# Projecting two chunks while the text rows arrive, S4 positions one chunk later, and an output stage in half tiles

### What does this kernel compute?

```python
h = s4d_kernel(log_dt, x, B, inv_A_real, A_imag, 1024)   # 4 x 128 rows of 1024
h = concatenate([h, txt], axis=1)                        # 640 rows of 1024
xn = layernorm(h)
u, gate = split(xn @ W_in.T, 2)                          # 2048 channels each
u = silu(causal_conv4(u) + conv_b)
dt, Bm, Cm = split(u @ Wx.T, [64, 80])                   # each through rmsnorm
delta = softplus(dt @ Wdt.T + dt_bias)
# state = exp(delta * A) * state + (delta * u) * Bm ; y = sum(state * Cm), 16 states a channel
h = h + ((y + u * D) * silu(gate)) @ W_out.T
x2 = layernorm(h)
q = x2 @ Wq.T; scores = q @ keys.T; gates = softmax of the 16 best of 64
h = h + ((x2 @ A_w.T) * gates) @ B_w.T * 2
```

### What does the change do?

It has these parts. In the front, the first two chunks (TOGETHER) are projected tile by tile as the text rows are normalized, where before only chunk 0 was; VectorE normalizes each tile before it takes the statistics of the next; the weights of chunk 0 are issued from ScalarE's queue, and the others wait for the second tile of rows; 12 products of the identity (WAKE_PRODUCTS) go ahead on TensorE; ScalarE evicts the two chunks halfway through the magnitudes. The S4 positions move from behind chunks 6 and 9 to behind 7 and 10, with the root, transpose and copy of the S4 tile and the Wx products one chunk later too. GpSimd adds 896 of the 1024 residual columns before its broadcasts and the other 128 after. In the output stage, statistics, normalized rows, transposes, evictions and router products go by halves of 512 columns, the first transposes come ahead of the third tile's last chunks, and the third tile's gated transposes stand between the two halves of the second tile's last product.

```diff
--- before.py
+++ after.py
@@ -60,12 +60,12 @@
 FULL_SLOTS, WARM_SLOTS = "full", "warm"
-S4_AFTER = (6, 9)
-WX_TEXT = {12: range(0, 6), 13: (6, 7), 14: (8, 9), 15: (10, 11)}
+S4_AFTER = (7, 10)
+WX_TEXT = {13: range(0, 6), 14: (6, 7), 15: range(8, 12)}
 WX_LATE = {0: (12, 13), 2: (14, 15)}
 WX_BEHIND = 5
-SILU_TEXT = {11: (0, 1, 2), 12: (3, 4), 13: (5,), 14: (6,)}
-S4_ROOT_AFTER, S4_TRANSPOSE_AFTER, S4_COPY_AFTER = 10, 12, 13
+SILU_TEXT = {12: (0, 1, 2), 13: (3, 4), 14: (5,), 15: (6,)}
+S4_ROOT_AFTER, S4_TRANSPOSE_AFTER, S4_COPY_AFTER = 11, 13, 14
 MS_EARLY_AT, SQUARES_EARLY_AT, ROOTS_EARLY_AT, RMS_EARLY_BEFORE, BC_EARLY_AFTER = 4, 2, 4, 6, 11
@@ -83,6 +83,7 @@
 RING_W = 3
+WAKE_PRODUCTS, TOGETHER = 12, 2
 W_PLACE = RING_W * KC * P + TXT_TILES * L + DC * RBC
@@ -233,16 +234,16 @@
             sp.dma_start(ident[:], a["ident"]).then_inc(id_ld, DMA)
-            sp.wait_ge(rows_ld[0], DMA)
+            sp.wait_ge(rows_ld[1], DMA)
...
-            for j in range(RING_W):
+            for j in range(1, RING_W):
                 load_wu(j)
-            for dst, src in ((flags[:], "flags"), (conv_w[:], "conv_w"), (conv_b[:], "conv_b"), (w_x, "w_x"),
+            for dst, src in ((flags[:], "flags"), (conv_w[:], "conv_w"), (conv_b[:], "conv_b"),
                              (keep["a_par"][:], "A"), (keep["dt_bias"][:], "dt_bias"), (keep["d_par"][:], "D"), (rms_w[:], "rms_w"), (warm_live[:], "warm_live"),
@@ -260,6 +261,8 @@
                 load_wu(j)
+                if j == RING_W + 1:
+                    sp.dma_start(w_x, a["w_x"]).then_inc(cst_ld, DMA)
                 if j == DC + RING_W:
@@ -308,6 +311,9 @@
                 for v in range(NV):
+                    if v == NV // 2:
+                        for c in range(TOGETHER):
+                            early_u(c)
                     last = act.activation(mag[:, :, v], small["zr"][:], ACT.Exp, scale=float(S4_STEPS[v]))
@@ -318,18 +324,21 @@
                 act.dma_start(rows[:, t], a["rows"][HS + P * t:HS + P * t + P, :]).then_inc(rows_ld[t], DMA)
+                if t == 1:
+                    act.dma_start(w_u[:, 0], a["w_u"][0]).then_inc(wu_ld[0], DMA)
             act.dma_start(s4_in[:], a["s4_in"]).then_inc(s4_ld, DMA)
...
                 root(i)
-                if i:
-                    transposed(i - 1)
-                if i == 1:
+                if i < 2:
+                    transposed(i)
+                if i == 2:
                     act.wait_ge(s4_ld, DMA * S4_LOADS)
...
                     act.activation(small["dt"][:], ldt, ACT.Exp).then_inc(ac, 1)
-            transposed(TXT_TILES - 1)
+            for i in range(2, TXT_TILES):
+                transposed(i)
             magnitudes()
@@ -361,7 +370,8 @@
             for c in range(DC):
-                early_u(c)
+                if c >= TOGETHER:
+                    early_u(c)
                 if c < 2:
@@ -420,6 +430,13 @@
+            def residual(cols):
+
+                link(pool.tensor_scalar(s4_rows[:, cols], s4_rows[:, cols], flags[:, 0:1], 1.0, ALU.mult, ALU.mult))
+                link(pool.tensor_tensor(s4_rows[:, cols], s4_rows[:, cols], xs[:, cols], ALU.add))
+
+            pool.wait_ge(res_ld, DMA)
+            residual(slice(P, L))
             pool.wait_ge(st_ld, DMA * 2 * STAGES)
@@ -427,9 +444,8 @@
-            pool.wait_ge(res_ld, DMA)
-            link(pool.tensor_scalar(s4_rows[:], s4_rows[:], flags[:, 0:1], 1.0, ALU.mult, ALU.mult))
-            link(pool.tensor_tensor(s4_rows[:], s4_rows[:], xs[:], ALU.add))
+
+            residual(slice(0, P))
@@ -462,12 +478,9 @@
-            dve.wait_ge(rows_ld[0], DMA)
-            moments(0)
             for i in range(TXT_TILES):
-                if i + 1 < TXT_TILES:
-                    dve.wait_ge(rows_ld[i + 1], DMA)
-                    moments(i + 1)
+                dve.wait_ge(rows_ld[i], DMA)
+                moments(i)
                 normalize(i)
@@ -652,14 +665,17 @@
+            for _ in range(WAKE_PRODUCTS):
+                pe.matmul(u_ps[1][:, 0:P], ident[:], ident[:], start=True, stop=True)
             norm_transpose(0)
             for i in range(TXT_TILES):
-                if i + 1 < TXT_TILES:
-                    norm_transpose(i + 1)
                 pe.wait_ge(ln_cp, i + 1)
                 cols = slice(P * i, P * i + P)
-                project(0, u_ps[0][:, cols], xnT[:, :, cols], i == TXT_TILES - 1)
-            for c in range(1, DC):
+                for c in range(TOGETHER):
+                    project(c, u_ps[c][:, cols], xnT[:, :, cols], i == TXT_TILES - 1)
+                    if c == 0 and i + 1 < TXT_TILES:
+                        norm_transpose(i + 1)
+            for c in range(TOGETHER, DC):
                 need(pe, u_early, c - 1)
@@ -1209,9 +1225,11 @@
                 n = sizes[i]
-                act.wait_ge(xt_mm, i + 1)
                 need(act, z_mm, i - 1)
-                act.copy(xnT[:, i % 2, :, 0:n], flat(i).rearrange("p (k t) -> p k t", t=P)[:, :, 0:n]).then_inc(xt_cp, 1)
+                for x in range(2):
+                    ks = slice(KC // 2 * x, KC // 2 * x + KC // 2)
+                    act.wait_ge(xt_mm, 2 * i + x + 1)
+                    act.copy(xnT[:, i % 2, ks, 0:n], flat(i).rearrange("p (k t) -> p k t", t=P)[:, ks, 0:n]).then_inc(xt_cp, 1)
@@ -1265,13 +1283,12 @@
                 n = sizes[i]
-                dve.wait_ge(o_mm, 2 * i + 2)
-                if i:
-                    dve.wait_ge(h2_part[i], 2)
                 for x in range(2):
                     cols = slice(512 * x, 512 * x + 512)
+                    dve.wait_ge(o_mm, 2 * i + (x + 1 if i < TILES - 1 else 2))
+                    if i:
+                        dve.wait_ge(h2_part[i], x + 1)
                     dve.tensor_tensor(h[0:n, i, cols], h[0:n, i, cols] if i else s4_rows[:, cols], out_half(i, x), ALU.add).then_inc(h2_ok, 1)
-                for x in range(2):
                     dve.wait_ge(h2_ok, 2 * i + x + 1)
@@ -1281,9 +1298,11 @@
                 newton_step(dve, mv[0:n, i, 1:2], mv[0:n, i, 3:4], mv[0:n, i, 2:3], LN_EPS, o_newton, 4 * i)
-                need(dve, xt_mm, i - 1)
-                dve.tensor_scalar(xn[0:n, i % 2], h[0:n, i], mv[0:n, i, 0:1], mv[0:n, i, 3:4],
-                                  ALU.subtract, ALU.mult).then_inc(xn_ok, 1)
+                need(dve, xt_mm, 2 * (i - 1))
+                for x in range(2):
+                    cols = slice(512 * x, 512 * x + 512)
+                    dve.tensor_scalar(xn[0:n, i % 2, cols], h[0:n, i, cols], mv[0:n, i, 0:1], mv[0:n, i, 3:4],
+                                      ALU.subtract, ALU.mult).then_inc(xn_ok, 1)
@@ -1343,13 +1362,15 @@
-            def products(i, terms, done):
+            def products(i, terms, done, between=None):
...
                 for x, at in order:
+                    if between is not None and (x, at) == (1, 0):
+                        gated(between)
                     lhs, rhs = terms[at]
@@ -1361,15 +1382,17 @@
                 n = sizes[i]
-                pe.wait_ge(xn_ok, i + 1)
-                for m in range(KC):
-                    mm = pe.transpose(flat(i)[:, P * m:P * m + n], xn[0:n, i % 2, P * m:P * m + P], ident[0:n, 0:n])
-                mm.then_inc(xt_mm, 1)
+                for x in range(2):
+                    pe.wait_ge(xn_ok, 2 * i + x + 1)
+                    for m in range(KC // 2 * x, KC // 2 * x + KC // 2):
+                        mm = pe.transpose(flat(i)[:, P * m:P * m + n], xn[0:n, i % 2, P * m:P * m + P], ident[0:n, 0:n])
+                    mm.then_inc(xt_mm, 1)
...
                 n = sizes[i]
-                pe.wait_ge(xt_cp, i + 1)
                 for m in range(KC):
+                    if m % (KC // 2) == 0:
+                        pe.wait_ge(xt_cp, 2 * i + m // (KC // 2) + 1)
                     mm = pe.matmul(flat(i)[0:RD, 0:n], w_q[:, m, :], xnT[:, i % 2, m, 0:n], start=(m == 0), stop=(m == KC - 1))
@@ -1395,13 +1418,14 @@
-            def up(i):
+            def up(i, between=None):
                 pe.wait_ge(zt_cp, i + 1)
-                products(i, [(zgT[:, i % 2, m, 0:sizes[i]], w_b[:, m, :]) for m in range(MC)], f_mm)
-
-            for i in range(TILES):
-                last_chunks(i)
+                products(i, [(zgT[:, i % 2, m, 0:sizes[i]], w_b[:, m, :]) for m in range(MC)], f_mm, between)
+
+            last_chunks(0)
+            last_chunks(1)
             features(0)
+            last_chunks(2)
             pe.wait_ge(q_ld, DMA * 2)
@@ -1419,8 +1443,7 @@
             down(2)
-            up(1)
-            gated(2)
+            up(1, 2)
             up(2)
```

### Where does the old version spend its time?

The page is one execution under the profiler, slowest core; times in us unless marked ns, Lnnn a source line. Parts: engine busy times, 40 slices in busy tenths (PEclk is TensorE's granted clock), DMA queues, the critical chain, the costliest instruction groups (busy, mean ns, idle before and its releaser), DMA issues. The chain is left out here.

```text
span 707.2 us, 8357 instructions; the slowest of 8 cores (698.3 to 707.2 us)
## 1 busy us (share of the span) xinstructions
PE 594.1 (84%) x2234; PEld 328.7 (46%) x2234; DVE 611.6 (86%) x1187; ACT 416.7 (59%) x1008; POOL 411.7 (58%) x188
## 2 busy tenths in 40 slices
PE   2999989999866777587697898898888679999897
PEld 2744444468643434344353544454454345454543
DVE  5999999348857999999999999999999999996722
ACT  2750103125247787877878888888888778761200
POOL 0080000000519989879879889989989989861100
PEclk9999999999976898988989999999999999999999
DMA  8221322147736008100100010201003300004401
GB/s 248 85 86 59 91 75 80 55 141 216 197 74 163 32 0 239 33 0 32 33 0 32 31 62 31 87 7 33 32 0 107 106 0 32 0 1 125 163 30 45
DMA packets 25624, 50.66 MB, mean 72 GB/s; under 512 B 5136, under 2 KB 13608, under 8 KB 25192
## 3 DMA queue, kind: packets, MB, share of 16 engines
q1 hardware_dynamic: 24856, 47.54, 22.1%
q10 hardware_dynamic: 720, 2.58, 1.3%
HBM read 48.18 MB, written 1.92 MB: 71 GB/s over the span
## 5 line engine op out<-in xcount | busy, mean ns | idle before, releaser
L972 POOL TENSOR_TENSOR drive<-du,raw_bc 128x1280 f32<-128x1280 f32 (+1 forms) x97 | 263.4, 2732 | 33.7 <-DVE pair L1010 21.3
L1010 DVE TENSOR_TENSOR_SCAN pair<-pair,drive 128x642 f32<-128x642 f32 x96 | 143.8, 1498 | 0.4 <-issue 0.4
L1140 PE MATMUL y_ps<-s4T,ident 128*128 128x320 f32 x256 | 89.9, 476 | 46.3 <-DVE s4T L1016 46.1
L884 ACT ACTIVATE pair<-span,a_par 128x320 f32<-128x320 f32 x256 | 124.9, 518 | 0.0
L625 PE MATMUL u_ps<-xnT,w_place 128*128 128x512 f32 (+1 forms) x304 | 113.9, 534 | 1.1 <-ACT raw_bc L296 1.0
L1140 PE MATMUL y_ps<-prod,ident 128*128 128x320 f32 x256 | 89.8, 476 | 22.7 <-DVE prod L1016 22.7
L875 ACT ACTIVATE warm_decay<-span,a_par 128x320 f32<-128x320 f32 x128 | 66.8, 522 | 45.7 <-DVE warm_decay L1004 45.6
L1140 PEld LDWEIGHTS y_ps<-s4T,ident 128*128 128x128 f32 x256 | 48.7, 204 | 92.4 <-DVE s4T L1016 73.8
L1082 PE MATMUL dt_ps<-xnT,w_g_sb 128*128 128x320 f32 x256 | 85.9, 446 | 0.0
L625 PEld LDWEIGHTS u_ps<-xnT,w_place 128*128 128x128 f32 x304 | 54.2, 198 | 57.5 <-issue 54.0
L972 POOL TENSOR_TENSOR w_place<-du,raw_bc 128x1280 f32<-128x1280 f32 x32 | 78.5, 2454 | 3.4 <-DVE pair L1010 3.1
(11 more groups left out here) (252 smaller groups left out, 877.6 us busy)
## 6 DMA issues: line engine op xcount, KB each, us to landing
w_place<-in_w_u SPq DMA_DIRECT2D x32, 512.0 KB, 4.0
w_g_sb<-in_w_g SPq DMA_DIRECT2D x16, 512.0 KB, 3.4
w_place<-in_w_out SPq DMA_DIRECT2D x4, 1280.0 KB, 9.3
w_place<-in_w_out SPq DMA_DIRECT2D x3, 1024.0 KB, 5.3
w_place<-in_rows ACTq DMA_DIRECT2D x4, 512.0 KB, 8.6
w_a_sb<-in_w_a SPq DMA_DIRECT2D x1, 2048.0 KB, 12.9
w_b_sb<-in_w_b SPq DMA_DIRECT2D x1, 2048.0 KB, 17.7
raw_bc<-bc_scr SPq DMA_DIRECT2D x8, 186.0 KB, 6.1
```

The lines of the kernel that those rows point to most:

```text
L884: act.activation(by_state(p)[:, x, 1:], span[:, c % 2, step], ACT.Exp, scale=a_par[:, k:k + 1]).then_inc(fexp_ok, 1)
L972: pool.tensor_tensor(to, steps_u, rows, ALU.mult).then_inc(drive_ok, many)
L1010: dve.tensor_tensor_scan(states[p % 2], states[p % 2], drive[p % RING_U][:, 1], 0.0, ALU.mult, ALU.add).then_inc(scan_ok, 1)
L1140: mm = pe.matmul(y_ps, ident[:], prod[p % RING_C][:, x], start=False, stop=(n == N - 1 and x == PAIR - 1))
```

### How long did it take before?

| what | value |
|---|---|
| time, median of 3 runs | 708.78 us (705.58 to 716.85) |
| the profiled execution, time and span of its slowest core | 709.04 us, 707.2 us |
| busy: PE, DVE, ACT, POOL | 84%, 86%, 59%, 58% |
| chain that ended last, as the page gives it | 644.28 to the end: PE 7%, DVE 1% of the span |
| last product of the front on PE, first of the scan | starts 198.55 us, 204.93 us |
| GpSimd's idle time ahead of its first broadcast (page, L427) | 125.5 us, to 177.34 us |

### What was expected?

VectorE's S4 chain was to set the second positions, and VectorE to pace an unchanged scan. The front's 6.3 us (7.0 less 0.7) plus the output stage's 1.2 us gave 7.5 us saved: 701.3 us, range 697.5 to 705.5 us.

### What happened to the run time?

The edit saved 0.6% of the run time.

Over 20 runs of each kernel the changed one takes 706.42 us (median; before 710.02 us): ratio 0.994, interval 0.9919 to 0.9961. So it is faster, by 2.8 to 5.8 us (under 1%), where 7.5 us were forecast. Its profiled execution took 706.55 us, with a span of 704.8 us. Two executions of the changed kernel took 732 and 752 us, with the cores of a die disturbed; the ratios leave such executions out.

A forecast was written before the change was run, and what follows sets the result against it.

The forecast's parts named there:

- within 2%: Whole kernel: a time within 2% of the kernel before, chance 0.94; faster by over 2% 0.04, slower by over 2% 0.02.
- 6.3 were forecast: Front: five chunks instead of six behind the second positions, 7.0 less 0.7 us, so 6.3 us earlier, kept up to the scan.
- TensorE then reaches the second positions about 1 us before VectorE has their weights, so VectorE's S4 chain sets that point: 97.8 us again: Front, second S4 positions: TensorE arrives early and waits for VectorE's weights, so they start at 97.8 us, later by some 0.7 us.
- one more chunk ahead of each half of the positions: Front, TensorE: a further chunk of about 7.0 us runs before each half, where TensorE had waited 1.64 and 3.27 us.
- The term for VectorE's later start: Front: VectorE normalizes tile by tile and starts S4 later than at 20.96 us, making the second positions some 0.7 us later.
- GpSimd's residual adds have slack either way: 0: End of the front: GpSimd's residual adds do not set the time, so splitting them gains 0 us.
- The output stage, forecast at 1.2 us shorter,: Output stage: 0.5 us from statistics by halves plus some 0.7 us from the gated transposes, 1.2 us saved.
- the 0.7 us forecast for the gated transposes: Output stage: gated transposes between the halves take away the 0.46 us wait and its neighbours, some 0.7 us.
- The rival in the prediction: Front: ScalarE stops halfway through the magnitudes, clock stays low, VectorE's S4 slips over 8 us; about 712 us, no separate chance.

### Why was the prediction wrong?

The forecast was 701.3 us, from 7.5 us saved, with a range of 697.5 to 705.5 us; measured were 706.42 us, a ratio of 0.994. The direction and "within 2%" were right, the size was not: some 4 us were saved. As means of the cores the scan started 4.2 us earlier where 6.3 were forecast, and the output stage became 1.2 us longer where 1.2 us shorter was forecast; the scan kept its length (437.5 against 436.9 us).

**The step that failed: "TensorE then reaches the second positions about 1 us before VectorE has their weights, so VectorE's S4 chain sets that point: 97.8 us again".** The forecast followed TensorE's own work and VectorE's S4 weights and left out the eviction (ScalarE's copy) of the two PSUM tiles that the projection writes to in turn. In the changed kernel TensorE has projected chunks 0 to 3 early, and then stands 4.55 to 6.58 us on all eight cores (5.22 us on the slowest) until ScalarE has evicted chunk 2, which it does only behind its second pair of sines; those wait for VectorE's angles, which are 1.5 us later than before. Chunk 4 starts at 50.75 us, not at 49.24 us (50.5 against 48.2 us as means), and the clock granted behind the idle time was 0.67 over 7 us, which costs another 1.8 us. The second positions started at 103.06 us. **This wait is the main cause that the gain is smaller than forecast**: with only that eviction put ahead of the second sines the wait and the low clock behind it are gone, the second positions start at 98.9 us, the scan starts 2.7 us earlier and the ratio is 0.9904 (0.9884 to 0.9923), some 6.8 us of 710. The interval still touches that of the full change (0.9919 to 0.9961), and the 6.8 us are not made up as forecast: the short chunks start 4.7 us earlier than in the kernel before (6.3 forecast), the scan 6.9 us earlier, and the output stage is 0.2 us longer. The kernel before had the same order and a wait of 1.0 us in the same place; it was the row to follow.

The Trainium skill's page "TensorE: Matmul & The Clock Gate" ("What's actually happening") says that the array's clock is half rate by default and that activity releases it; the traces agree, with 0.67 granted in the 7 us behind 5.22 us of idle time and 1.00 without it.

**What brought the gain: the places.** The forecast took it to be both the early start of the projection and the places of the S4 positions, one chunk later. With the places moved alone the ratio was 0.9926 (0.9896 to 0.9955) and the front's short chunks started 6.7 us earlier, where the full change gave 2.2 us and 6.3 us were forecast. With all of the change but the places the ratio was 1.0015 and the short chunks started 2.0 us later than before. So the idea that one more chunk ahead of each half of the positions removes the waits (1.64 and 3.27 us) was right, and the rest of the front's change was, in this order of ScalarE, a cost at that point. Its parts (two chunks together, normalization tile by tile, the first weights' queue, the products ahead) were not undone one by one, other than that queue, and with it as before the short chunks started 4.3 us later still; VectorE's later start, 2.3 us as a mean, is in it. Even with chunk 2 evicted earlier the short chunks started at 145.4 us, 2.1 us later than with the places alone.

**The term for VectorE's later start** was put at 0.7 us; it measured 1.5 us between the slowest cores (22.48 against 20.96 us) and 2.3 us between the means of all cores (22.2 against 19.9 us). It stands for VectorE beginning its S4 work later because it normalizes tile by tile. VectorE waits 1.55 and 1.22 us for ScalarE's roots between the tiles, where ScalarE is busy with the copies that now stand ahead of them.

**"GpSimd's residual adds have slack either way: 0"** was wrong. On most cores the front ends with GpSimd: on five of eight cores of the kernel before and on six of the changed one the scan starts 0.5 to 0.6 us after its last add, and in the changed kernel VectorE ends at 197.5 us and GpSimd at 201.4 us on the slowest core. The changed kernel's scan starts 4.2 us earlier though its short chunks start only 2.2 us earlier. The shorter adds behind the broadcasts (0.8 us in rows of the changed kernel, 3.5 us before) account for part of these 2.0 us: done alone, the split shortened the way from the short chunks to the scan by 1.2 us (52.9 against 54.1 us) and brought the scan 0.9 us ahead, with a ratio of 0.9998 (0.9972 to 1.0024). What the rest comes from was not isolated. In that run the adds started 1.5 us later behind the first broadcast than before (24.4 against 22.9 us), which is within what single cores differ by (20.3 to 25.1 us before).

**The output stage, forecast at 1.2 us shorter,** was 1.2 us longer in the changed kernel (61.1 against 59.9 us) and 1.5 us shorter when it was the only change (58.3 us). In the trace the mechanism and its size were right for the stage alone; its time, a ratio of 1.000 (0.9972 to 1.0028), neither confirms nor excludes that. What fails in the full change lies ahead of the first down product, which starts 16.8 us after the stage's first product against 15.4 us; behind it five of eight cores show the 0.7 us forecast for the gated transposes (43.5 us to the end against 44.3 us). In the full change the second tile's rows land later, GpSimd's add of them starts 5.3 us after the stage's first product as a mean and 4.2 us in the stage alone, and it falls on VectorE's short steps: 0.75 and 1.19 us instead of 0.16 us each on the slowest core. On half of the cores the third tile's products, now ahead of the router's, then take 2.73 to 3.56 us and not 1.94 us, at a lower clock. With these products put first again the stage took 60.2 us. Holding GpSimd's adds back until the short steps were done only moved the collision to the normalized rows (2.99 us against 1.00 us). Why the rows land later is open. In the kernels with the old front the first add starts after 3.5 us on some core and after 4.2 to 4.4 us as a mean; in those with the changed front (leaving out the one that holds the adds) never before 4.46 us, with means of 5.3 to 5.8 us, also with the old output stage. The queue that carries chunk 0's weights is not the cause: with it as before the mean is still 5.3 us. The times of the variants of this stage (0.994 to 0.9957) don't part them.

**The rival in the prediction,** that ScalarE's stop halfway through the magnitudes delays VectorE's S4 chain, did not come about: ScalarE evicts the two chunks at 30.84 us with no idle time before it, and VectorE's first product with the magnitudes, at 46.80 us, doesn't wait for them.

### What carries over to other kernels?

When a change lets an engine run ahead, follow every resource it will ask for next, the eviction of its PSUM tiles above all, through the in-order queue of the engine that frees it; here a wait of 1 us there before the change was where the head start ended. Undo or apply the parts one by one: here four constants started the scan 2.1 us earlier than the full change did. At a barrier between stages look at the last row of each engine, GpSimd too, and not only at the busiest one.

### What was not expected of the hardware?

GpSimd has no instruction that counts as busy between its last broadcast and the next add for 8.6 to 16.5 us, over all cores of all runs (13.48, 15.43 and 16.02 us in the rows shown), and the adds behind that time ended the front on most cores of both kernels. The trace does not show what fills it. On the slowest core of the kernel before, the semaphore that the add waits for is complete at 186.41 us, and two rows that configure GpSimd (MODIFY_POOL_CONFIG, at 186.31 and 186.35 us) are the last ones ahead of the add at 199.88 us.

VectorE operations on one element per partition that read two operands from the on-chip memory SBUF took up to 1.25 us beside a GpSimd add, against 0.16 us alone; the step between them with one such operand kept its 0.15 us (three cases in all the runs). An add with one input in PSUM and the statistics kept their 0.69 us beside the add at 644.46 us of the kernel before with only its output stage changed. The Trainium skill's page "SBUF — State Buffer" ("Who interferes with whom") says that the two engines share a port pair, that a VectorE instruction with two SBUF inputs contends with a GpSimd instruction that reads SBUF, and that one with at most one SBUF input does not contend, outside the performance modes that use both pairs; these rows agree. It also names tensor_scalar among the operations that can take both pairs in a performance mode; the normalized rows are made by it, and with the add held back both engines were slower at once, 2.99 us for 1.00 us of VectorE and 2.66 us for 2.50 us of GpSimd.
